# Attention on one core: the last row chunk's high and low parts stacked in one product, four match_replace rounds in place of five, and a new placement of the score units

### What is the reference?

```python
# batch 16, seq_len 1024, 16 heads of 16, 512 sampled keys
u = max(1, min(seq_len, int(SAMPLING_FACTOR * math.log(seq_len + 1))))      # 34
Q, K, V = proj(Wq, bq), proj(Wk, bk), proj(Wv, bv)
K_sample = K[:, :, sample_idx, :]
scores_sample = jnp.einsum('bhsd,bhud->bhsu', Q, K_sample) / scale
M = scores_sample.max(axis=-1) - scores_sample.mean(axis=-1)
_, top_idx = jax.lax.top_k(M, u)
Q_reduce = jnp.take_along_axis(Q, top_idx[..., None], axis=2)
attn_scores = jnp.einsum('bhud,bhsd->bhus', Q_reduce, K) / scale
attn_probs = jax.nn.softmax(attn_scores, axis=-1)
context = jnp.einsum('bhus,bhsd->bhud', attn_probs, V)
out = jnp.broadcast_to(V.mean(axis=2, keepdims=True), (batch, H, seq_len, HD))
out = out.at[b_idx, h_idx, top_idx].set(context)
out = out.transpose(0, 2, 1, 3).reshape(batch, seq_len, d_model)
return out @ Wo + bo
```

### What does the change do?

The fifth chunk grows from 32 to 64 rows: the 32 rows stand in it twice. Rows 32 to 63 of `d_hi`, the second copy, get the low parts, so that one product over the chunk adds high and low. Rows 64 to 127 of the chunk in `d_hi` and `hot` are zeroed once, and the spread's products all read 128 partitions. So a group of the spread has nine products in place of ten. The match_replace of the last round is left out. The counts of units come from a table for each engine, and can be placed at more points than before; the moves are mostly of one or two units.

```diff
-CHUNKS = [(P, [0]), (P, [0]), (P, [1]), (P, [1]), (2 * REST, [0, 1])]
+TWICE = 4 * REST
+CHUNKS = [(P, [0]), (P, [0]), (P, [1]), (P, [1]), (TWICE, [0, 1])]
...
+class placer:
+    def __init__(self, units, batch, counts):
+        self.units, self.batch, self.counts, self.slot, self.first = units, batch, counts, 0, 0
+    def next(self):
+        return self.counts[self.slot]
+    def done(self):
+        return self.first
+    def __call__(self):
+        if self.counts is not None:
+            count = self.counts[self.slot]
+            self.units(self.batch, self.first, count)
+            self.slot, self.first = self.slot + 1, self.first + count
...
+PE_UNITS = (0, 0, 0, 0, 0, 1, 4, 9, 1, 1, 1, 1, 2, 2, 1, 1, 1, 1, 1, 3, 1, 1, 2, 0, 2, 2, 1, 1, 1, 1, 2, 2, 0, 2, 1, 1, 2, 2, 2, 0, 1, 1, 2, 0, 4)
+ACT_UNITS = (0, 0, 0, 5, 9, 1, 2, 1, 2, 3, 0, 1, 1, 3, 3, 0, 1, 1, 3, 3, 0, 1, 1, 3, 2, 0, 1, 2, 3, 2, 6, 1, 3)
+DVE_UNITS = (0, 0, 0, 0, 0, 1, 3, 1, 9, 1, 1, 2, 4, 1, 1, 4, 2, 1, 1, 2, 4, 1, 1, 2, 4, 0, 1, 3, 4, 1, 1, 1, 1, 2, 0, 4)
...
-        d_lo = sb("d_lo", [P, NC, C], F32R)
+        d_lo = sb("d_lo", [P, NC - 1, C], F32R)
...
+            dve.memset(d_hi[TWICE:, NC - 1, :].bitcast(F32), 0.0)
+            dve.memset(hot[TWICE:, :, NC - 1, :].bitcast(F32), 0.0).then_inc(prep, 1)
...
             def choose(k, r):
-                per = 3 * ROUNDS
+                per = 3 * ROUNDS - 1
...
+                if r == ROUNDS - 1:
+                    return
                 dve.sem_inc(passed["vec"], 1)
                 dve.match_replace(m_work[:, :], top8[:, r, :], m_work[:, :], NEG).then_inc(top_step, 1)
...
             def output_low(k, c):
...
+                if c == NC - 1:
+                    low = slice(n // 2, n)
+                    dve.tensor_tensor(d_hi[low, c, :], ps_w[low, 0, C:2 * C], d_hi[low, c, :].bitcast(F32), ALU.subtract
+                                      ).then_inc(dlo_ok, 1)
+                else:
+                    dve.tensor_tensor(d_lo[0:n, c, :], ps_w[0:n, 0, C:2 * C], d_hi[0:n, c, :].bitcast(F32), ALU.subtract
+                                      ).then_inc(dlo_ok, 1)
...
-                        for part in (d_hi, d_lo):
-                            ins = pe.matmul(ps_w[:, a, C * i:C * i + C], hot[0:n, a % 2, c, P * i:P * i + P], part[0:n, c, :],
-                                            start=(c == 0 and part is d_hi), stop=(c == NC - 1 and part is d_lo))
+                        for part in (d_hi, d_lo)[0:2 if n == P else 1]:
+                            ins = pe.matmul(ps_w[:, a, C * i:C * i + C], hot[:, a % 2, c, P * i:P * i + P], part[:, c, :],
+                                            start=(c == 0 and part is d_hi), stop=(n < P))
...
             # PE's body: the spread
                 for a in range(4):
-                    some(LAST + a, 1)
+                    some()
                     spread(k, a)
```

More of the change, by code:

```diff
@@ L491, in row_head @@
         return c // 2 * GROUP + np.arange(P) % GROUP
-    return np.concatenate([half * GROUP + np.arange(REST) % GROUP for half in range(HALVES)])
+    return np.tile(np.concatenate([half * GROUP + np.arange(REST) % GROUP for half in range(HALVES)]), 2)
 def row_rank(c):
@@ L498, in row_rank @@
         return c % 2 * RANKS + np.arange(P) // GROUP
-    return np.tile(2 * RANKS + np.arange(REST) // GROUP, HALVES)
+    return np.tile(2 * RANKS + np.arange(REST) // GROUP, 2 * HALVES)
 def mask_columns(c, j):
-    return slice(0, P) if c < 4 else slice(P + 2 * REST * j, P + 2 * REST * (j + 1))
+    return slice(0, P) if c < 4 else slice(P + TWICE * j, P + TWICE * (j + 1))
 def block_masks():
-    m = np.zeros((P, P + 2 * REST * HALVES), np.float32)
+    m = np.zeros((P, P + TWICE * HALVES), np.float32)
     f = np.arange(P)
@@ L547, in await_count @@
         eng.wait_ge(signal, count)
+PE_UNITS = (0, 0, 0, 0, 0, 1, 4, 9, 1, 1, 1, 1, 2, 2, 1, 1, 1, 1, 1, 3, 1, 1, 2, 0, 2, 2, 1, 1, 1, 1, 2, 2, 0, 2, 1, 1, 2, 2, 2, 0, 1, 1, 2, 0, 4)
+ACT_UNITS = (0, 0, 0, 5, 9, 1, 2, 1, 2, 3, 0, 1, 1, 3, 3, 0, 1, 1, 3, 3, 0, 1, 1, 3, 2, 0, 1, 2, 3, 2, 6, 1, 3)
+DVE_UNITS = (0, 0, 0, 0, 0, 1, 3, 1, 9, 1, 1, 2, 4, 1, 1, 4, 2, 1, 1, 2, 4, 1, 1, 2, 4, 0, 1, 3, 4, 1, 1, 1, 1, 2, 0, 4)
+for placed in (PE_UNITS, ACT_UNITS, DVE_UNITS):
+    assert sum(placed) == UNITS
 def attention_program(nc, xn_tok, t_tok, t2_tok, wq, wk, wv, wo, bq, bk, bv, bo, sample_idx,
@@ L568, in attention_program @@
         ident = sb("ident", [P, P])
-        masks = sb("masks", [P, P + 2 * REST * HALVES])
+        masks = sb("masks", [P, P + TWICE * HALVES])
         mean_m = sb("mean_m", [P, HALVES, HEADS])
@@ L1060, in body @@
             def body(k, left):
-                def some(first, count):
-                    if left > 1:
-                        units(k + 1, first, count)
+                some = placer(units, k + 1, ACT_UNITS if left > 1 else None)
                 if left > 1:
                     mean(k + 1)
+                some()
+                if left > 1:
                     keys(k + 1)
+                some()
+                if left > 1:
                     values(k + 1)
+                some()
                 if left > 2:
                     turned(k + 2)
-                some(0, EARLY)
+                some()
                 if left > 2:
                     samples_turned(k + 2)
-                some(EARLY, FIRST - EARLY)
+                some()
                 rows_turned(k, 0)
                 for c in range(NC):
-                    u = FIRST + PER * c
-                    some(u, 1)
+                    some()
                     exponents(k, c)
-                    some(u + 1, 1)
+                    some()
                     if c > 0:
@@ L1083, in body @@
                     normalise(k, c)
-                    some(u + 2, 1)
+                    some()
                     if c < NC - 1:
                         rows_turned(k, c + 1)
-                    some(u + 3, PER - 5)
+                    some()
                     probs_turned(k, c)
-                    some(u + PER - 2, 2)
+                    some()
                 output_high(k, NC - 1)
-                some(LAST, 60 - LAST)
+                some()
                 if left > 2:
                     sampled_keys(k + 2)
-                some(60, 4)
+                some()
+                some()
                 if left > 2:
@@ L1119, in _ @@
         def _(dve):
-            dve.memset(k_st[:, :, :, :].bitcast(F32), 0.0).then_inc(prep, 1)
+            dve.memset(k_st[:, :, :, :].bitcast(F32), 0.0)
+            dve.memset(d_hi[TWICE:, NC - 1, :].bitcast(F32), 0.0)
+            dve.memset(hot[TWICE:, :, NC - 1, :].bitcast(F32), 0.0).then_inc(prep, 1)
             dve.memset(first_row[:, :], 0.0).then_inc(base_ok, 1)
@@ L1309, in output_low @@
                 dve.wait_ge(dhi_ok, u + 1)
-                dve.tensor_tensor(d_lo[0:n, c, :], ps_w[0:n, 0, C:2 * C], d_hi[0:n, c, :].bitcast(F32), ALU.subtract
-                                  ).then_inc(dlo_ok, 1)
+                if c == NC - 1:
[5 more added lines that the diff above has]
+                                      ).then_inc(dlo_ok, 1)
             def one_hot(k, a):
@@ L1328, in body @@
             def body(k, left):
-                def some(first, count):
-                    if left > 1:
-                        units(k + 1, first, count)
+                some = placer(units, k + 1, DVE_UNITS if left > 1 else None)
                 criterion(k)
@@ L1339, in body @@
                         common_row(k + 1)
+                    some()
                 top_list(k)
-                some(0, 1)
+                some()
                 rows(k)
-                some(1, TURNED - 1)
+                some()
                 if left > 2:
@@ L1346, in body @@
                     token_mean(k + 2)
-                some(TURNED, EARLY - TURNED)
+                some()
                 if left > 2:
                     samples_turned(k + 2)
-                some(EARLY, FIRST - EARLY)
+                some()
                 block_queries(k, 0)
@@ L1360, in body @@
                     row_sums(k, c)
-                    some(u + 1, 1)
+                    some()
                     if c > 0:
                         output_low(k, c - 1)
-                    some(u + 2, 2)
+                    some()
                     if c < NC - 1:
                         block_queries(k, c + 1)
-                    some(u + 4, PER - 4)
+                    some()
                 context(k, NC - 1)
@@ L1374, in body @@
                     residual(k, a)
-                some(LAST + 4, 56 - LAST)
+                some()
                 if left > 2:
                     sampled_keys(k + 2)
-                some(60, 4)
+                some()
+                some()
                 if left > 2:
@@ L1597, in spread, with early @@
                     for c, (n, _) in enumerate(CHUNKS):
-                        for part in (d_hi, d_lo):
```

(47 more changed lines are left out.)

### Where does the old version spend its time?

The page is one execution under the profiler, slowest core; times in us unless marked ns, Lnnn a source line. Parts: engine busy times, 40 slices in busy tenths (PEclk is TensorE's granted clock), DMA queues, the critical chain, the costliest instruction groups (busy, mean ns, idle before and its releaser), DMA issues. The chain is left out here.

```text
span 4115.9 us, 63277 instructions
## 1 busy us (share of the span) xinstructions
PE 3426.1 (83%) x18320; PEld 2765.2 (67%) x18320; DVE 2330.5 (57%) x7949; ACT 1624.4 (39%) x2970; POOL 679.7 (17%) x616
## 2 busy tenths in 40 slices
PE   8999868888888888898898888889546633999999
PEld 6777656776776776676676677677334422788888
DVE  4555457656567667667666766755335541444444
ACT  2222145445355455355445445534224321333333
POOL 3444302022022022012202202101100023000000
PEclk9999989888889899899898998978656656999999
DMA  2323344233233223323323323322043322212221
GB/s 66 117 97 111 103 106 114 80 93 85 71 91 87 86 81 92 85 76 89 99 77 94 86 77 93 83 66 76 16 147 117 122 65 56 84 68 86 92 92 62
DMA packets 256135, 358.83 MB, mean 87 GB/s; under 512 B 42576, under 2 KB 205280, under 8 KB 251872
## 3 DMA queue, kind: packets, MB, share of 16 engines
q1 hardware_dynamic: 245472, 333.52, 27.5%
q0 software_dynamic: 10496, 23.61, 2.4%
HBM read 132.38 MB, written 88.28 MB: 54 GB/s over the span
## 5 line engine op out<-in xcount | busy, mean ns | idle before, releaser
L1223 DVE CUSTOM_DVE_ANT_0 a_gain<-a_ps_sc,a_gain 128x256 f32<-128x256 f32 x2048 | 771.5, 422 | 340.9 <-ACT a_gain L1017 210.9
L1507 PE MATMUL a_ps_sc<-a_k_st,a_q_st 128*128 128x256 f32 x4096 | 836.3, 339 | 133.8 <-DVE a_mx L1223 108.0
L1017 ACT ACTIVATE a_gain<-a_ps_sc 128x512 f32<-128x512 f32 x1024 | 599.9, 598 | 668.6 <-PE a_ps_sc L1507 560.3
L1507 PEld LDWEIGHTS a_ps_sc<-a_k_st,a_q_st 128*128 128x128 f32 x4096 | 639.8, 216 | 287.3 <-DVE a_mx L1223 174.3
L887 POOL DMA_INDIRECT a_xr<-xn_tok,a_pick_row x80 | 77.2, 965 | 1811.2 <-DVE a_pick_row L1264 1717.8
L424 PE MATMUL f_ps_conv<-f_pad_hi,f_w_hi 128*128 128x512 f32 x576 | 240.9, 418 | 3.9 <-DVE f_w_lo L389 3.9
L425 PE MATMUL f_ps_conv<-f_pad_lo,f_w_hi 128*128 128x512 f32 x576 | 235.9, 409 | 0.0
L426 PE MATMUL f_ps_conv<-f_pad_hi,f_w_lo 128*128 128x512 f32 x576 | 235.2, 408 | 0.0
L2517 DVE TENSOR_TENSOR s_act_f<-s_silu,s_ps_gu 128x512 f32<-128x512 f32 x128 | 88.1, 688 | 249.7 <-ACT s_silu L2461 249.7
L1599 PE MATMUL a_ps_w<-a_d_hi,a_hot 128*128 128x256 f32 (+1 forms) x640 | 228.7, 373 | 1.0 <-issue 1.0
L1574 PE MATMUL a_ps_w<-a_probT,a_v_tok 128*128 128x128 f32 (+1 forms) x1536 | 211.9, 297 | 0.4 <-ACT a_probT L1048 0.4
(11 more groups left out here) (270 smaller groups left out, 6921.2 us busy)
## 6 DMA issues: line engine op xcount, KB each, us to landing
a_q_st<-a_q_hi SPq DMA_DIRECT2D x256, 128.0 KB
a_q_st<-a_q_lo SPq DMA_DIRECT2D x256, 128.0 KB
f_xin<-x SPq DMA_DIRECT2D x32, 512.0 KB, 3.6
t_tok<-f_t_sb SPq DMA_DIRECT2D x16, 1024.0 KB, 6.4
xn_tok<-f_xn_sb SPq DMA_DIRECT2D x16, 1024.0 KB, 4.5
a_xn<-xn_tok SPq DMA_DIRECT2D x16, 1024.0 KB, 5.3
a_k_st<-a_ks_hi SPq DMA_DIRECT2D x512, 32.0 KB
a_k_st<-a_ks_lo SPq DMA_DIRECT2D x512, 32.0 KB
```

The costliest lines, as they stand in the source:

```text
L1017: act.activation(gain[:, u % 2].rearrange("p a s -> p (a s)"), ps_sc[:, u % 2, 1, :], ACT.Relu).then_inc(s_gain, 1)
L1223: ins = dve.tensor_tensor_reduce(gain[:, u % 2, j, :], ps_sc[:, u % 2, 0, HALF * j:HALF * j + HALF], gain[:, u % 2, j, :], 1.0, NEG, ALU.a ...
L1507: ins = pe.matmul(ps_sc[:, u % 2, part, HALF * j:HALF * j + HALF], q_st[:, s, P * i:P * i + P], k_st[:, s, j, HALF * part:HALF * part + HA ...
```

### How fast was the old version?

| | before |
|---|---|
| median of 3 runs | 4107.42 us (4092.22 to 4108.53) |
| span of the profiled execution | 4115.9 us |
| PE busy | 3426.1 us (83%) |
| PEld busy | 2765.2 us (67%) |
| DVE busy | 2330.5 us (57%) |
| ACT busy | 1624.4 us (39%) |
| POOL busy | 679.7 us (17%) |
| granted TensorE clock, mean | 0.873 |

### Did it help?

New time over old: 0.974, so faster.

The kernel after takes 4000.14 us (median of 4 runs, 3981.35 to 4018.65), against 4104.22 us before in the same comparison: a ratio of 0.974, 95% interval 0.971 to 0.978, or 104 us less. The forecast was 4040 us, with 4008 to 4078 us as its range. The profiled execution was the quickest of the four, so its trace shows more gain than the median.

What follows compares the result with a forecast made beforehand. TensorE was taken to bound the attention. The spread's 64 us and the list's 19 us, with moved units at zero, made 83 us; about four fifths, 67 us, was kept, giving 4040 us, range 4008 to 4078.

Steps and rivals of the forecast that it cites:

- the spread's term: In the spread, nine 128-row products per group take 1.08 us, 0.50 us less; eight groups in 16 turns make 64 us.
- the granted clock can fall when TensorE idles less: Across the kernel, less TensorE idling may lower its clock; one of two reasons for keeping 67 of 83 us.
- The second reason: In the spread, the units' waits for VectorE can take up some of the gain; also behind keeping 67 of 83 us.
- the moved units: Units placed elsewhere in the turn are small shifts: net zero, uncertain by some 20 us either way.
- strongest way to the other side: Moved units bring new waits of 6 us per turn on VectorE's chain: about 4120 us; slower by over 0.5% has 0.03.
- The fifth match_replace: In the chain TensorE awaits for the chosen list, dropping the last match_replace saves 1.2 us a turn, 19 us.
- VectorE did not take the spread's gain back: In the spread, VectorE could take back part of the gain, but idles 0.95 us before a one-hot.
- The larger last chunk costs little: In the last chunk, 64-column products stay limited by weight loads; VectorE and ScalarE passes keep their length per row.

### Why was the prediction right in direction and too small in size?

**What caused the gain.** The spread multiplies one-hots with values in groups of products. Before, eight products of 128 rows were followed by two of 32 rows, and TensorE lost time at each change of height (a product's height is the number of rows it reads). After, nine products all read 128 rows. With the kernel before changed in this one respect (its 32-row products padded with zeros to 128 rows, still ten of them) the time fell from 4102.5 to 4002.7 us. Put the other way: with the ninth product cut to its 64 real rows, and the units in their old places, it rose from 3954.5 to 4019.4 us. The height of the products is the main cause, not their number. It acts in two ways: by the steps between products, which are seen directly, and by the time at the lower clock, for which the link is measured but not explained.

**The size of the spread's term was right at full clock.** The forecast was 0.50 us for each of 128 groups, 64 us. Two groups and the score unit between them took 3.62 us before, 2.88 us with ten products of 128 rows and 2.64 us after; four such pairs make a turn, so 3.9 us a turn and 63 us in all. Three quarters of it come from the height, one quarter from the product that is gone.

**The step that failed: "the granted clock can fall when TensorE idles less".** For this, and for units that wait on VectorE, a fifth of the sum, 16 us, was taken off. The clock went the other way. Before, five of the 16 spreads ran wholly at half clock with TensorE busy throughout; a full one of these took 26.2 us where 16.0 us was usual at a clock of 0.96. With all products at 128 rows no spread did. Padding the 32-row products alone took 94 us out of the spreads between two traces. The steps explain 3.0 us a turn, 48 us; the other 46 us are clock. The second reason did not hold either: in a spread after the change TensorE was busy for 10.60 of 10.60 us. So what the forecast had as a loss was a gain.

What the trace shows of it is this. In each of the five spreads the clock had fallen in the last chunk, and with the 32-row products it stayed low to the end of the spread, 24.4 us for the spread's own products in the one shown. With 128-row products the same fall, 3.4 us ahead of a spread, was over when the spread began, and that spread ran at 1.00. But the short products are not the whole condition: with them kept and only the units moved, 15 of the 16 spreads ran at 0.94 or more, and the low clock lay in the last chunk instead. Why the clock stays low in some spreads is open.

**The second step that failed: the moved units were put at zero net.** They cost 46 us: with the stacked chunk and four rounds but the old places the kernel took 3954.5 us, against 4000.1 us. The new places alone, on the kernel before, made it 4133.9 us, 31 us slower. The prediction's strongest way to the other side had named waits of the moved units, at 6 us a turn, but the measured loss is 2.9 us a turn and only part of it is waits. About 0.95 us a turn is visible at full clock, 0.79 us of it from chunk 1 to chunk 2, where TensorE has three units in a row and waits for VectorE's maxima. The rest goes with the clock in the last chunk, which takes 20.4 us or 26.8 us with the same instructions. The granted clock has two levels here, 1.0 and 0.5, so the time at the lower one is twice the share missing from a run's mean clock, times its span: by the medians about 825 us with the old places and 890 us after. As products follow each other every 0.21 us there and every 0.12 us at full clock, 65 us less would give at most 28 us, an estimate, and 15 us at full clock make 43 of the 46 us. Undoing the three-in-a-row repaired that stretch (12.32 to 11.54 us) and still gave 4019.4 us, since the last chunk was at the low clock in 12 of 14 turns. What decides which turns fall is open.

**The fifth match_replace was on the path, and a little more than forecast.** Forecast 1.2 us a turn, 19 us; the stretch up to the list became 1.47 us shorter, and with the replacement put back 1.50 us longer again, 24 us, with 4024.7 us measured. The forecast had counted the instruction alone, 1.20 us. In the rounds before it, an operation of this chain follows the one before after 1.4 us, which holds the loading of the eight values (0.08 us) and the gaps between.

**VectorE did not take the spread's gain back**: it still sits idle 1.41 us before the first of its two one-hots. **The larger last chunk costs little, as forecast.** In turns with the old places, from its scores to its output product, TensorE takes 17.58 us with 64 rows at full clock, and 17.28 us with 32 rows with the clock low for only the last 0.4 us. That is some 0.3 to 0.5 us a turn, at most 8 us in all.

In sum, from 4104 us: the spread at full clock 63 us less, the list 24 us less, the places 46 us more, and the remaining 63 us less are the spreads at half clock and other stretches at a higher clock. That last figure is what is left over. Its size fits the clock: by the medians the time at the lower level fell from about 1010 us before to 825 us with the old places, and by the steps of 0.21 and 0.12 us the 185 us less are worth at most 79 us, an estimate. The forecast missed by only 40 us because two errors went against each other: the clock's gain was left out and turned into a loss, and the cost of the places was left out. That is luck.

### What carries over to other kernels?

In a run of full-height products, look at the start-to-start steps around the ones that read fewer partitions: a short operand padded with zeros to 128 rows was quicker here than the real rows alone. Where a stretch runs at either clock level, judge a new order of work by its median on the chip and by its full-clock turns side by side, for a repair of 0.8 us a turn was outweighed by the clock.

### What did the runs show of the hardware?

A group at half clock, in the kernel before (timeline of TensorE):

```profile
1061.80 0.41 PE L1599 MATMUL a_ps_w<-a_d_hi,a_hot 128*128 128x256 f32 x1
1062.01 0.41 PE L1599 MATMUL a_ps_w<-a_d_lo,a_hot 128*128 128x256 f32 x1
1062.36 0.58 PE L1599 MATMUL a_ps_w<-a_d_hi,a_hot 32*128 32x256 f32 x1
1062.74 0.41 PE L1599 MATMUL a_ps_w<-a_d_lo,a_hot 32*128 32x256 f32 x1
1063.08 0.58 PE L1599 MATMUL a_ps_w<-a_d_hi,a_hot 128*128 128x256 f32 x1
```

- A change of height costs time in both directions. At full clock the step into a 32- or 64-row product is 0.21 us where 0.12 us is usual, and the one out is 0.21 us behind two products of 32 rows and 0.31 us behind one of 64; at half clock the step into the 32-row product is 0.35 us where 0.21 us is usual. Two short products in a group (1.58 us for 1.20 us) and one (3.02 us over eight groups) both cost about 0.38 us a group, which fits a cost for each change of height better than one for each short product. The Trainium skill, in "TensorEngine Tiling (Array Packing)", Key Properties, says: "Changing tiling mode (not just tile) drains the TensorE". By that rule the steps around a product of fewer rows should grow, and the traces agree, with 0.21 to 0.31 us for 0.12 us.
- Two products of 32 rows, or one of 64, at the end of a group also lengthen what follows: the step to the second product of the next group is 0.22 us, and the score unit behind takes 0.58 us in place of 0.48 us in both cases. That two short products in a row do not return to the short step either (0.22 us between them at full clock) was not explained by any run.
- A stretch can stay at the lower clock with TensorE busy all the time: 26.20 us busy in 26.20 us at a granted clock of 0.50. The Trainium skill, in "TensorE: Matmul & The Clock Gate", Part 1, gives start-to-start as the column count over 1.2 GHz at the lower level and over 2.4 GHz plus about 2.5 ns at the higher one. For 256 columns that is an estimate of 0.213 and 0.109 us, and the rows show 0.21 and 0.12 us: they agree at the lower level, and at the higher one the measured step is 0.01 us longer, which is what counts here.
